# A chain of normalised attention and expert layers: the second of two norms in a row taken from the first one's variance, the first operands and the constants sent in another order

### What is the reference?

```python
x = x + attn_full(layernorm(x))          # 16 heads of 8, softmax over all 1024 tokens
x = x + relu_ffn(layernorm(x))
h = layernorm(x)                         # causal, then local attention, both on h
h = h + causal(rmsnorm(h, norm1_w))      # rmsnorm(x, w): x * rsqrt(mean(x*x) + 1e-6) * w
h = h + local(rmsnorm(h, norm2_w))
x = x + h
x = x + relu_ffn(layernorm(x))
x = x + attn_padded(layernorm(x))
h = layernorm(x); x = x + h + experts(rmsnorm(h, rms_w))   # best 2 of 8 experts
x = x + attn_sink(layernorm(x))
h = layernorm(x); x = x + h + experts(rmsnorm(h, rms_w))
```

### What was edited?

- Ahead of the causal attention and of both expert layers, `normed_twice` writes both norms from the tokens: one GpSimd step gives both scales, and two VectorE steps write XN (both norms) and h (the first). The squares on ScalarE, the second power on GpSimd and the `scaled` step that read h are gone there. The norm ahead of the local attention stays.
- For batch 0 the split into three parts is four VectorE instructions (`split_all`) where VectorE and GpSimd took turns. The first 32 of 128 rows (four heads) are sent at once, keys by the sync queue and queries by the scalar queue; the other 96 rows go behind the load of the first unit. PQ has two buffers, and QK lies in the second.
- The constants are packed into three arrays. The first is one transfer at the start; the other two are issued behind batch 0's operands, and only the steps that read them wait for them.
- The zeroing of scr_y is one transfer for each batch behind the load of its third unit, where it was four in a row behind the second load of batch 0.
- The leads and the look at short queues become tables that hold the values of before.

```diff
-LEAD = 15000.0
-SHORT = 900.0
+LEADS = dict(full=(0, -15, -30, -45), ffn1=(0, -15, -30, -45), causal=(0, -15, -30, -45), local=(0, -15, -30, -45), ffn2=(0, -15, -30, -45), padded=(0, -15, -30, -45), moe1=(0, -15, -30, -45), sink=(0, -15, -30, -45), moe2=(0, -15, -30, -45))
+URGENT = dict(none=0)
+SHORT = dict(pe=900.0, act=900.0, dve=900.0, pool=900.0, sp=900.0)
...
-    XN, XT, HB, QK, TT, PQ = Ring("XN", 1), Ring("XT", 2), Ring("HB", 3), Ring("QK", 1), Ring("TT", 1), Ring("PQ", 1)
+    TK, FC, shared = Ring("TK", 2), Ring("FC", 1), {}
+    XN, XT, HB, QK, TT, PQ = Ring("XN", 1), Ring("XT", 2), Ring("HB", 3), Ring("QK", 0, [(1,)], shared), Ring("TT", 1), Ring("PQ", 0, [(0,), (1,)], shared)
...
-    weights, zeroed, ones_in, experts_in = given("c1", 0, 20000.0), [], [], []
+    weights, zeroed, ones_in, experts_in = [], [], [], []
...
+        def normed_twice(src, src_ready):
+            s = add("stats", [("dve", 2300, "stats")], dict(src=src_ready), b=b, src=src)
+            r = add("rstd", [("pool", 2700, "rstd")], dict(v=[s["stats"]]), b=b, of="both")
+            xn = add("norm", [("dve", 2130, "norm")], dict(v=[r["rstd"]]), dict(dst=XN), b=b, src=src, ring="XN", at=8)
+            h = add("norm", [("dve", 2130, "norm")], dict(v=[r["rstd"]]), dict(dst=HB), b=b, src=src, ring="HB", at=0)
+            return h.use["dst"], [h["norm"]], xn.use["dst"], [xn["norm"]]
...
-            return [add("biased", [("pool", 2350, "biased")], dict(x=ready), b=b, bias=name)["biased"]]
+            return [add("biased", [("pool", 2350, "biased")], dict(x=ready, c=weights), b=b, bias=name)["biased"]]
...
-        def split(x, ready, r, n, what, A):
+        def split(x, ready, r, n, what, A, first=False):
+            if first:
+                s = add("split_all", [("dve", 3750, "split_all")], dict(src=ready), dict(pq=PQ, rest=TT), b=b, x=x, r=r, n=n)
+                pq, parts, read = s.use["pq"], [s["split_all"]], [s["split_all"]]
+                s.use["rest"].give(s["split_all"])
+                return (pq, parts), read
...
+        def sent(pq, parts, what, name, engine, r0, r1):
+            s = add("split_out", [(engine, 6 * ISSUE, "")], dict(parts=parts), b=b, pq=pq, r0=r0, r1=r1, n=T, what=what, A=ATT["full"],
+                    dmas=lambda s: [("%s_%s%s" % (what, name, b), 6, 2500, 12 * (r1 - r0) * T / 250)])
+            return s["dma"]
+        def first_out(k, q):
+            out = [sent(*k, "k", "first", "sp", 0, 32), sent(*q, "q", "first", "act", 0, 32)]
+            state["k"], state["q"] = [out[0]], [out[1]]
+            def rest(loaded):
+                state["k"].append(sent(k[0], loaded, "k", "out", "sp", 32, 128))
+                state["q"].append(sent(q[0], loaded, "q", "out", "act", 32, 128))
+                k[0].give(*state["k"])
+                q[0].give(*state["q"])
+                weights.append(add("consts", [("sp", 2 * ISSUE, "")], dict(q=state["q"]), dmas=lambda s: [("c1", 2, 3000, 11000)])["dma"])
+            state["rest"] = rest
 
...
-                s = add("load", [("sp", ISSUE * n, "")], dict(q=state["q"], k=state["k"], ones=ones_in if A.tops else []), takes, A=A, b=b, u=u, o=o,
+                s = add("load", [("sp", ISSUE * n, "")], dict(q=state["q"][:u + 1], k=state["k"][:u + 1], ones=ones_in if A.tops else []), takes, A=A, b=b, u=u, o=o,
                         dmas=lambda s, n=n: [("q_in%s" % s.use["qo"].i, n, 2000, 1300)])
                 U = dict(u=u, qo=s.use["qo"], qo2=s.use.get("qo2"), ko=s.use["ko"], load=[s["dma"]], read=[])
-                if A.name == "full" and b == 0 and u == 1:
-                    zeroed.append(add("zero", [("sp", 6000 * NB, "")], dict(q=state["q"]), dmas=lambda s: [("zeroed", NB, 15000, 0)])["dma"])
+                if "rest" in state:
+                    state.pop("rest")([s["dma"]])
+                if A.name == "full" and u == 2:
+                    zeroed.append(add("zero", [("sp", 6000, "")], dict(loaded=[s["dma"]]), b=b, dmas=lambda s: [("zeroed%s" % b, 1, 15000, 0)])["dma"])
...
-            state["k"], k_read = split(("XT", xt), t, 128, T, "k", A)
+            state["k"], k_read = split(("XT", xt), t, 128, T, "k", A, b == 0)
             es, m_read = mixed(t, xt, h, "wbd", None, 0)
-            state["q"], q_read = split(("HB", h), es, 128, T, "q", A)
+            state["q"], q_read = split(("HB", h), es, 128, T, "q", A, b == 0)
             h.give(*q_read)
+            if b == 0:
+                first_out(state["k"], state["q"])
...
-            h, ready = layernorm(("x", b), state["x"], HB)
+            h, ready, xn, r2 = normed_twice(("x", b), state["x"])
             state["h"] = dict(use=h, ready=ready, at=("h", h))
-            xt, t = normed_h(0)
+            xt, t = normed_h(0, xn, r2)
...
         def experts():
-            h, ready = layernorm(("x", b), state["x"], HB)
-            xn, r2 = rms(h, ready)
+            h, ready, xn, r2 = normed_twice(("x", b), state["x"])
             xt, t, read = transposed(("XN", xn), 0, 128, XT, 0, r2, scale=("rmsw", 0))
-            s = add("residual", [("pool", 2350, "residual")], dict(h=ready, x=state["x"]), b=b, h=h)
+            s = add("residual", [("pool", 2350, "residual")], dict(h=ready, x=state["x"], xn=r2), b=b, h=h)
             xa = [s["residual"]]
-            h.give(s["residual"], r2[0])
+            h.give(s["residual"])
...
-CONST0 = ("ident", "wbd", "wvT", "wvb", "outT")
-CONST1 = ("identb", "outb", "b2", "abo", "fW1", "fb1", "fW2", "n1w", "gq", "gdown", "gup", "gwo", "lqkv", "lwo", "aWq", "aWkv", "aWo", "abq", "abk",
-          "abv", "bqkv", "bWo", "bE", "bS", "cgg", "cgl", "cb", "mC", "mL", "mA", "mB", "mBt", "mBt1", "iota", "gateT", "rmsw", "below", "onesb")
-HALF = ("identb", "mC", "mL", "mA", "mB", "mBt", "mBt1", "below", "onesb")
-def program(nc, d, out, scr, scr_m, scr_y, scr_o):
+PACKS = dict(first=("ident", "wbd", "wvT", "wvb", "outT"),
+             rest=("outb", "b2", "abo", "fW1", "fb1", "fW2", "n1w", "gq", "gdown", "gup", "gwo", "lqkv", "lwo", "aWq", "aWkv", "aWo", "abq", "abk",
+                   "abv", "bqkv", "bWo", "bE", "bS", "cgg", "cgl", "cb", "iota", "gateT", "rmsw"),
+             half=("identb", "mC", "mL", "mA", "mB", "mBt", "mBt1", "below", "onesb"))
...
-        PQ = sb("PQ0", [128, 3, T + 32], BF)
+        PQ = [sb("PQ%d" % i, [128, 3, T + 32], BF) for i in range(2)]
...
+        QK = PQ[1][:, :, :].rearrange("p a b -> p (a b)")[:, 0:2 * NT * 192].bitcast(F32).rearrange("p (n c) -> p n c", c=192)
...
+            def split_out(s):
+                r0, r1, n, D = s["r0"], s["r1"], s["n"], s["A"].D
+                w.wait_all(s.needs["parts"])
+                to = scr[s["what"], s["A"].name][s["b"]][r0 // D:r1 // D]
+                for j, part in enumerate(SLOTS[s["what"]]):
+                    eng.dma_start(to[:, D * j:D * j + D, :], PQ[s["pq"].i][r0:r1, part, 0:n]).then_inc(S[s.signals["dma"].name], 16)
...
+            def split_all(s):
+                r, n, pq = s["r"], s["n"], PQ[s.use["pq"].i]
+                w.wait_all(s.needs["src"])
+                w.wait_all(s.use["pq"].after)
+                w.wait_all(s.use["rest"].after)
+                last(v.tensor_copy(pq[0:r, 0, 0:n], split_view(s["x"], r, n)))
+                settled()
+                last(v.tensor_tensor(T1[0:r, 0:n], split_view(s["x"], r, n), pq[0:r, 0, 0:n], ALU.subtract))
+                settled()
+                last(v.tensor_copy(pq[0:r, 1, 0:n], T1[0:r, 0:n]))
+                settled()
+                v.tensor_tensor(pq[0:r, 2, 0:n], T1[0:r, 0:n], pq[0:r, 1, 0:n], ALU.subtract).then_inc(S["split_all"], 1)
 
...
-                src, add = (MV[b][:, :, 1], 1e-5) if s["of"] == "mv" else (SS[b][:, :], 1e-6)
-                p.tensor_scalar(RS[b][:, :], src, add, None, ALU.add).then_inc(S["pool_seq"], 1)
+                src, add = (SS[b][:, :], 1e-6) if s["of"] == "ss" else (MV[b][:, :, 1], 1e-5)
+                n = 16 if s["of"] == "both" else 8
+                if n == 16:
+                    p.tensor_scalar(RS[b][:, 8:16], src, 1.0 + 1e-6, 1e-5 * 1e-6, ALU.mult, ALU.add).then_inc(S["pool_seq"], 1)
+                    seq += 1
+                p.tensor_scalar(RS[b][:, 0:8], src, add, None, ALU.add).then_inc(S["pool_seq"], 1)
                 seq += 1
                 w.wait_ge("pool_seq", seq)
-                p.tensor_tensor(RS[b][:, :], RS[b][:, :], POWER[:, :], ALU.pow).then_inc(S["rstd"], 1)
+                p.tensor_tensor(RS[b][:, 0:n], RS[b][:, 0:n], POWER[:, 0:n], ALU.pow).then_inc(S["rstd"], 1)
 
...
-                w.wait_ge("c1", C1)
+                w.wait_all(s.needs["c"])
...
-            for c, group_ in (("c0", CONST0), ("c1", CONST1)):
-                for n in group_:
-                    eng.dma_start(C[n][tuple(slice(None) for _ in d[n].shape)], d[n]).then_inc(S[c], 16)
+            eng.dma_start(P["first"][:, :], d["first"]).then_inc(S["c0"], 16)
+            def consts(s):
+                w.wait_all(s.needs["q"])
```

(89 more changed lines are left out.)

23 lines of the change are left out of this document (10 added, 13 removed).

### What does the profiler show before the change?

One profiled execution on the slowest core, in us unless ns is written; L12 is line 12 of the kernel. 1 busy time (PEld: TensorE's weight loads), 2 busy tenths in 40 slices (PEclk: granted clock), 3 DMA queues, 4 the chain that ended last, 5 costly groups with the idle time before them and its releaser, 6 DMA issues.

```text
span 2644.3 us, 49987 instructions
## 1 busy us (share of the span) xinstructions
PE 2282.2 (86%) x19922; PEld 1227.0 (46%) x19922; DVE 1612.5 (61%) x3439; ACT 1482.6 (56%) x2313; POOL 626.7 (24%) x549
## 2 busy tenths in 40 slices
PE   3478888888888999999999989999998788899894
PEld 2011122223232243335543545675687765667894
DVE  5799998998996031333532664365765666665653
ACT  1057776775768979887678445534443234444441
POOL 4110000001011020121331223123525442243532
PEclk7589999999999999999999998998997889899997
DMA  5630000001001011212322122532555732145884
GB/s 141 200 99 25 14 27 14 14 27 44 14 15 40 19 43 34 61 49 61 78 65 50 33 73 71 159 100 60 154 163 171 208 105 74 58 119 161 255 245 127
DMA packets 167517, 229.46 MB, mean 87 GB/s; under 512 B 21608, under 2 KB 91760, under 8 KB 167160
## 3 DMA queue, kind: packets, MB, share of 16 engines
q1 hardware_dynamic: 154936, 207.39, 27.3%
q0 software_dynamic: 8192, 16.79, 2.2%
q10 hardware_dynamic: 4160, 2.10, 0.3%
HBM read 151.81 MB, written 74.95 MB: 86 GB/s over the span
## 4 chain that ended last, share of the span: by engine, by line
PE 46%; DVE 20%; ACT 9%; issue 8%; POOL 8%; DMA 6%; SPq 3%; POOLq 0%; DVEq 0%; ACTq 0%
DVE MS L1434 11%; PE PS L1069 11%; ACT PT L1225 8%; PE PS L1052 7%; PE PS L1021 6%; PE PS L1118 4%; PE PS L1033 4%; POOL scr_y L1625 3%; POOL PT L1634 3%; PE PS L1135 2%; PE PS L913 2%; PE PS L952 2%; PE PS L942 2%; PE PS L1079 2%; DMA WB<-in_mW 1%
## 5 line engine op out<-in xcount | busy, mean ns | idle before, releaser
L1225 ACT ACTIVATE PT<-PS 128x1024 f32<-128x1024 f32 (+5 forms) x1216 | 1035.5, 912 | 512.1 <-PE PS L1052 504.9
L1434 DVE TENSOR_REDUCE MS<-PS 128x2 f32<-128x1024 f32 (+3 forms) x736 | 775.8, 1097 | 154.4 <-PE PS L1033 151.8
L1069 PE MATMUL PS<-PT,VA 128*9 128x512 f32 (+9 forms) x6720 | 565.4, 440 | 10.4 <-ACT PT L1225 8.1
L1052 PE MATMUL PS<-QO,KO 51*128 51x512 bf16 (+11 forms) x3360 | 450.4, 307 | 79.2 <-DVE MS L1434 40.1
L1033 PE MATMUL PS<-KO,QO 48*128 48x512 bf16 (+3 forms) x1984 | 299.5, 328 | 79.3 <-DVE MS L1434 55.4
L1052 PEld LDWEIGHTS PS<-QO,KO 51*128 51x128 bf16 (+4 forms) x3360 | 154.9, 95 | 423.5 <-ACT PT L1225 144.1
L1118 PE MATMUL PS<-SG,WB 128*128 128x128 f32 x2208 | 285.7, 283 | 18.6 <-DMA WB<-in_mW 15.9
L1118 PEld LDWEIGHTS PS<-SG,WB 128*128 128x128 f32 x2208 | 268.6, 198 | 26.5 <-DMA WB<-in_mW 17.2
L1033 PEld LDWEIGHTS PS<-KO,QO 48*128 48x128 bf16 (+1 forms) x1984 | 111.9, 97 | 354.9 <-DVE MS L1434 163.2
L1463 DVE RECIPROCAL RC<-PS 128x16 f32<-128x16 f32 x144 | 36.4, 253 | 341.2 <-PE PS L1079 341.1
L1247 ACT ACTIVATE HM<-PS 128x384 f32<-128x384 f32 x184 | 90.3, 491 | 226.7 <-PE PS L1118 226.7
(11 more groups left out here) (175 smaller groups left out, 2540.1 us busy)
## 6 DMA issues: line engine op xcount, KB each, us to landing
WB<-in_mW SPq DMA_DIRECT2D x184, 384.0 KB, 4.1
scr_o<-SG SPq DMA_DIRECT2D x40, 256.0 KB, 3.5
PT<-scr_y SPq DMA_DIRECT2D x16, 512.0 KB, 5.3
KO<-scr_k_full SPq DMA_DIRECT2D x32, 204.0 KB
scr_k_full<-PQ SPq DMA_DIRECT2D x24, 256.0 KB
scr_q_full<-PQ SPq DMA_DIRECT2D x24, 256.0 KB
QO<-scr_q_full SPq DMA_DIRECT2D x32, 192.0 KB
scr_q_causal<-PQ SPq DMA_DIRECT2D x24, 256.0 KB
```

The costliest lines, as they stand in the source:

```text
L1052: p = mm(pb[0:kn, h2, at:at + tn], k[:, k0:k0 + kn], q[:, t0:t0 + tn], start=not masked, stop=True, skip_group_check=masked)
L1069: p = mm(bank[32 * h:32 * h + D + 1, c0:c0 + tn], va[0:kn, :], pt[0:kn, h % 2, at:at + tn], start=s["first"] and j == 0, stop=s["last"] an ...
L1225: e = activation(pt[0:r, :, a:b], ps[0:r, :, a:b], ACT.Exp, scale=s["A"].scale)
L1434: v.tensor_reduce(to, got, AX.X, ALU.max).then_inc(S["top"], 1)
```

### How long did it take before?

| | |
|---|---|
| time, median of 3 | 2637.26 us (2633.72 to 2643.04) |
| profiled execution, its own time | 2646.17 us |
| its span in the trace | 2644.3 us |
| TensorE busy | 2282.2 us, 86% of the span |
| VectorE busy | 1612.5 us, 61% |
| ScalarE busy | 1482.6 us, 56% |
| GpSimd busy | 626.7 us, 24% |
| mean granted TensorE clock | 0.936 |

### Did it help?

Run time went down by 2.2%.

The changed kernel takes 2584.29 us (median of 8, 2575.38 to 2587.43) against 2639.66 us for the kernel before (8 runs, 2633.72 to 2651.21): a ratio of 0.9783, 95% interval 0.9764 to 0.9801. That is 55 us less. It is faster, as forecast; the time lies inside the range of 2578 to 2628, and the gain is 20 us above the 35 that were forecast.

What follows compares the result with a forecast made beforehand. The prediction took VectorE to bound the kernel from the first maximum at 72.4 us to 600 us. Start 27 us plus norms 8 us gave 35 us, so 2637 - 35 = 2602 us, with a range of 2578 to 2628.

Steps and rivals of the forecast that it cites:

- Start, how early: Batch 0's split and constants at the start: first maximum at about 35 us, some 37 earlier; 27 us of VectorE's idle time won.
- Start, what reaches the end: From the first maximum to 600 us VectorE bounds the kernel, so the start's 27 us shift goes through to the end.
- Norms: Twelve second norms lose squares, one power and a read of h, about 6 us latency each; counted as 8 us.
- The rival: Planner's order changes for the whole run; a worse order in the expert layers gives about 2650 us; chance of slower 0.06.

### Why was the prediction right, and by which terms it was off?

The direction and the range held; the sum did so by luck in part. The forecast was 35 us: 27 for an earlier start, which was to reach the end in full, and 8 for the norms. Measured were 55 us. With only the start changed the kernel took 7 us less, with only the norms 18.

**Start, how early: somewhat less than forecast.** The first maximum of a score was expected at about 35 us; it came at 43.4, which is 29.0 us earlier than the 72.4 before, and not 37. VectorE was to fill 27 us of its idle time between 20 and 80 us; its work there rose from 26.97 to 51.34 us, by 24.4. Batch 0's first cast comes at 17.4 us, where it came at 14.8. The split of its queries is done behind another batch's norm on VectorE (they are sent at 27.3 us), and the first load begins only at 33.7.

**Start, what reaches the end: this step failed.** The shift was to go through to the end, since the stretch up to 600 us is bound by VectorE. It did go through that stretch: with only the start changed, the last batch's full attention was 31 us earlier. But the median fell by only 7 us. An argument from what bounds the next 500 us says nothing of the 2000 us behind, where TensorE is 90% busy and the batches' expert layers meet. In that kernel they met badly. At 1900 us TensorE had 45.2 us less left to do than in the kernel before; between 1900 and 1950 us it worked only 22.2 us and waited 27.0 in three waits, and at 1950 us it had 17.9 us less left to do. With a lead of 16 us between batches for 15, the same edit met no such hole and was worth 24 us.

**Norms: 8 us came out in the old order, but not by the reason given.** The saved latency was priced by the 16.7 us for which VectorE waited for the second scale. Of these, 15.6 us stand ahead of the local attention, in the norm that the change keeps; so the price had next to nothing under it, and that the kernel with the squares and the second power left out and every step in its old place took 8 us less agrees with it by luck. It also hardly matters, since the change doesn't keep the order. With the norms alone changed and the order planned anew, the kernel took 18 us less, and with a lead of 16 us it took 67 us less than the kernel before at that lead. The term was mis-sized here: over the four pairs with and without the double norm (either start, either lead) it is worth 18, 48, 67 and 22 us, 39 in the mean. The start, over its four pairs, is worth 7, 37 and 24 us and once costs 21, 12 in the mean; with so wide a scatter that isn't told apart from nothing.

**The rival: real, but to the other side.** A worse order, to about 2650 us, was named as the way to lose. The order did decide some tens of microseconds, in favour of the change: of the 55 us, 7 come with the start alone, 18 with the norms alone, and 30 only with both in this one order. With leads of 15.1 us for 15 the changed kernel takes 2616 us, with 16 us 2628 us. The kernel before, moved to 16 us, takes 2673 us.

**The main cause of the outcome** has two parts. The double norm, with an order that was planned for it, is worth 39 us in the mean of the four pairs and gained in each of them. The rest is an order that happens to suit: over the leads of 15, 15.1 and 16 us the changed kernel takes 2609 us in the mean, 30 us less than the kernel before at its own lead of 15, and the 55 us are the best of the three. The earlier start is the smaller part. The work that the double norm saves isn't what counts, nor is the latency by itself: with both taken out of the old order (some 60 us of latency, an estimate from one such norm at 5.1 us) the kernel took 8 us less. A longer chain is not borne by the new order either: 70.4 us of GpSimd work put ahead of the scales cost 75 us, which leaves the kernel 21 us slower than the one before. Every engine runs its steps in one planned order, so a late step holds up what stands behind it on its engine, and an early one waits for its place. The Trainium skill, "Perfetto Trace Analysis", section "Tensor Engine Instruction (MATMUL, LD_WEIGHTS)", calls VectorE, ScalarE and GpSimd strict first-in, first-out. The runs agree: with the squares and the second power left out of the old order, what the last second norm needed was there at 2436.9 us, VectorE stood idle for 0.9 us at a time in front of other instructions, and the norm ran at 2444.2, in its place.

What stays open: which property of the new order gains. In every kernel planned with the double norm the last batch enters the causal attention near 1010 to 1040 us, and in every one planned without it near 1260 to 1310; what that is worth by itself wasn't tried. Nor was it tried which other meetings of batches cost time in each order; one was seen (two batches around an expert layer's scatter, with one XN buffer), and that it was this buffer which cost the 27 us wasn't tested. Of the 58 us between the profiled executions 23 are shorter busy time of TensorE at a higher granted clock (0.952 against 0.936), and what raised the clock wasn't tested. The packing of the constants, the zeroing and the second PQ buffer weren't tried one by one. That a step's lateness costs nearly its full length was measured with GpSimd work, which both delays the chain and occupies the engine; the two weren't separated.

### What carries over to other kernels?

In a kernel whose engines follow a statically planned order, an edit changes two things, the work and the order. Measure the same work in two or three neighbouring orders (here a lead of 15, 15.1 and 16 us: 2584, 2616 and 2628 us) before a gain of 1 to 2% is credited to the work. Here a shorter chain paid 8 us in its old order and 18 to 67 in orders planned with its new length, and a chain that was longer than planned cost its whole excess.

A lead that is won at the start should be followed through the run, not assumed to last because the next stretch has a clear bound. One instruction of each layer (its first and last start) shows the order of the batches; what is left to do shows in the busiest engine's busy time from a moment to the end. The first alone misleads: with only the start changed, the last batch's last sink attention was still 34 us early at 2173 us, when 27 us of the lead had been lost by 1950 us.

A wait that prices a change should be traced to the place that the change touches. One line of code can serve several uses, and here its waits stood almost all in the use that was kept.

### What did the runs show of the hardware?

A power on GpSimd takes 1.67 us for 128x8 and 2.93 us for 128x16 elements, so two vectors of scales in one instruction save only 0.4 us against two instructions; the gain of the pair is the round trip. The four steps of the split of 128x1024 elements took 0.69, 1.23, 0.69 and 1.23 us on VectorE (3.9 us with their gaps), where GpSimd needed 2.1 us for each of the two subtractions.

The mean granted clock differs between executions of one kernel, and the time with it: two executions of the kernel before, in one group, took 2627.0 us at 0.946 and 2649.3 us at 0.936.
